# Two graph attention layers: the low half of the probabilities turned by the DMA engines, work moved between VectorE, ScalarE and GpSimd, and forty products of the identity in head 1

## The chip, the cores and the metric

The kernel runs on all 8 cores of one Trainium2 chip, one batch element per core, with no traffic between cores. A core has TensorE (PE in the profile, its weight loads PEld), VectorE (DVE), ScalarE (ACT), GpSimd (POOL), and SyncE (SP), whose queue issues the DMAs of the kernel before. The time is that of the slowest core in device microseconds, and the number that counts is the median of the runs. All rows are of core 2, the slowest of the profiled execution.

## The reference

```python
def _L0_gnn_ref(inp, adj, W1, W2, W3):          # dense layer
    h1, h2, h3 = inp @ W1, inp @ W2, inp @ W3
    e = jax.nn.leaky_relu(jnp.einsum('bnd,bmd->bnm', h1, h2), 0.2)
    e = jnp.where(adj[None] > 0, e, NEG_INF)
    return jax.nn.relu(jax.nn.softmax(e, -1) @ h3)

def _L1_gnn_ref(h, adj, W, a):                  # 4 heads of 64
    q = (h @ W).reshape(B, N, H, D)
    e = e_src[:, :, None, :] + e_dst[:, None, :, :]   # q.a_src, q.a_dst
    e = jnp.where(e >= 0, e, 0.2 * e)
    e = jnp.where(mask, e, NEG_INF)
    attn = jax.nn.softmax(e, axis=2)
    return jax.nn.elu(einsum('bijh,bjhd->bihd', attn, q))

x = layernorm(x + L0(x, adj, W1, W2, W3))
x = layernorm(x + L1(x, adj, W, a))
```

x is 8 x 2048 x 256 in fp32, adj 2048 x 2048 in int32. A core has 2048 rows, which are 16 tiles of 128.

## The kernel before, in words

**Dense layer.** For each row tile t (16 of them) TensorE makes the scores `e` in four banks of 512 columns. Scores and sums want more than fp16, so operands are split into a high and a low fp16 part and three products are summed: `make_e` is 24 products of 512 columns. VectorE adds the edge bias and takes the maximum (`mask`), applies the leaky ReLU in place (`leaky`, two halves), and makes the shift of the softmax. ScalarE takes the exponential of the whole tile (`exponentials`). TensorE turns the tile in 16 fp32 transposes (`turn_p`, four banks of four), ScalarE writes the fp16 high part of each turned bank (`high_pT`), VectorE the low part (`low_pT`), and `make_pv` sums high times high, high times low and low times high: 48 products of 257 or 256 columns. Then come the residual, the layer norm, and `turn_x1` and `make_q`, which make the second layer's q. On every second tile `make_y` prepares two further tiles' left operand.

**The order** is written out by hand, one program per engine, with semaphores between them. In the loop over t every engine works on two tiles: TensorE makes `e` of t+1 between the transposes of t. `probs` has two slots, one per tile. `e_ps` has three banks, so the fourth bank of a tile waits for its first `mask`. SP's queue loads, for every tile, two halves of `adj` and two of the turned `adj` (512 KB each), and each load waits for the work that frees its buffer (`bias_made`, `linked_full`). Everything behind a waiting load in that queue waits too.

**Between the layers** ScalarE and VectorE make the first masks of head 0 during the last dense tiles (`near_step`, `near_cut`, with `NEAR_STEPS` and `NEAR_CUTS` saying how many per tile). They need the row `s_near`, which goes over HBM (`spread_s`). One term of the weights of q is made by GpSimd in the start (`partition_all_reduce`, then a power), and `scale_w` waits for it on VectorE.

**Heads.** For head h and source tile j a mask (number n = 16h + j) says where source j attends. ScalarE makes a step function of it (`step`, 2048 columns, only 1024 for head 0, whose masks are made in a near and a far half), VectorE cuts it with the edges in two instructions (`cut`), and TensorE multiplies both parts of the mask with v for 16 target tiles: a near pass over the first 8 target tiles for all j, then a far pass over the other 8, each 512 products of 65 columns. The masks lie in a ring of 20. v is split in a high part (`high_part`, ScalarE) and a low part (`low_part`, VectorE). `TAKEN_AT` and the like say behind which mask VectorE takes the sums of a finished pass out of PSUM. The last pass runs in groups of target tiles (`GROUPS`, sizes 2, 2, 2, 1, 1), and behind each group come the last norm and the stores.

`keep_warm(n)` is n products of the 128 x 128 identity with itself, whose result nobody reads.

## Time and profile before

| | |
|---|---|
| median of 3 runs | 418.12 us (417.66 to 418.95) |
| profiled execution | 417.22 us, of which the span of its slowest core is 415.4 us |
| TensorE busy | 390.7 us, 94% |
| VectorE busy | 341.8 us, 82% |
| ScalarE busy | 276.7 us, 67% |
| chain that ended last | PE 40%, ACT 28%, DVE 14%, issue 9%, DMA 6% |
| DMA | 46.17 MB, mean 111 GB/s |

The 1.8 us between the span and the execution's time lie outside the first and the last instruction. Matmuls are pipelined, so the duration of one says little: the distance between starts in the timeline is what a product costs. A wait row says which engine's work ended the wait; waits of an engine that is not the bound cost nothing.

### The profile page before, as it was taken

Reading aid. Unit: us, or ns where it says so; the run is one execution under the profiler, and the core shown is the slowest. Engines: PE = TensorE matmul, PEld = TensorE weight load, DVE = VectorE, ACT = ScalarE, POOL = GpSimd, SP = SyncE. Lnnn points to the kernel's source line nnn. Section 1 sums busy time; section 2 is a strip of 40 time slices with the busy share of each in tenths; the row PEclk is TensorE's granted clock in tenths of the full one; section 3 lists DMA queues with packets and bytes.
Section 4 is the critical chain, followed back from the end, with each engine's and each line's share of the span. In section 5 each row is a group of like instructions: output and inputs, shape, how many; then the busy total and the mean of one; then the engine's idle time right before and its main releaser. Section 6 shows DMA issues by size and latency. Waiting matters only on the chain.

```text
span 415.4 us, 14055 instructions; the slowest of 8 cores (408.6 to 415.4 us)
## 1 busy us (share of the span) xinstructions
PE 390.7 (94%) x6189; PEld 328.3 (79%) x6189; DVE 341.8 (82%) x835; ACT 276.7 (67%) x318; POOL 31.8 (8%) x49
## 2 busy tenths in 40 slices
PE   8899989999999999979999989899897999999991
PEld 8756667678667776756787679899897999999991
DVE  2499698778887887758888878999988999978985
ACT  2525454655465646547776668799999999999153
POOL 0300000100110011001001111000000000000021
PEclk9999999999999999999999999899999999999997
DMA  7779556345643563474536312302002000000024
GB/s 193 219 171 301 130 159 204 72 147 189 200 126 90 194 204 82 173 200 105 164 140 204 105 35 75 106 5 105 5 3 89 18 5 3 6 3 5 3 68 141
DMA packets 16968, 46.17 MB, mean 111 GB/s; under 512 B 1597, under 2 KB 6922, under 8 KB 16522
## 3 DMA queue, kind: packets, MB, share of 16 engines
q1 hardware_dynamic: 16906, 45.27, 36.4%
q8 instruction: 48, 0.79, 0.8%
q14 instruction: 14, 0.11, 0.1%
HBM read 43.12 MB, written 2.14 MB: 109 GB/s over the span
## 4 chain that ended last, share of the span: by engine, by line
PE 40%; ACT 28%; DVE 14%; issue 9%; DMA 6%; POOL 1%; SPq 1%; POOLq 0%; DVEq 0%; ACTq 0%
ACT masks L1166 23%; PE e_ps L353 14%; PE out_ps L403 6%; PE out_ps L405 5%; PE out_ps L404 5%; PE pT_ps L388 5%; DMA probs<-xT 3%; PE x_ps L425 2%; DMA s_near<-s_first 2%; PE y_ps L336 2%; DVE probs L676 1%; ACT v L1196 1%; DVE pT_lo L709 1%; ACT grown L1202 1%; DVE masks L1267 1%
## 5 line engine op out<-in xcount | busy, mean ns | idle before, releaser
L1085 PE MATMUL acc<-v,masks 128*128 128x65 f16 x4096 | 136.4, 194 | 4.8 <-DVE masks L1269 3.4
L1085 PEld LDWEIGHTS acc<-v,masks 128*128 128x128 fp8e4 x4096 | 135.4, 98 | 5.8 <-DVE masks L1269 4.1
L1166 ACT ACTIVATE masks<-probs,d_huge 128x2048 fp8e4<-128x2048 f32 (+1 forms) x64 | 108.5, 1773 | 0.0
L531 ACT ACTIVATE pT_hi<-pT_ps 128x512 f16<-128x512 f32 x64 | 38.2, 597 | 69.9 <-PE pT_ps L388 69.7
L403 PE MATMUL out_ps<-h_hi,pT_hi 128*128 128x257 f16 x256 | 70.6, 276 | 5.0 <-DVE pT_lo L709 5.0
L405 PE MATMUL out_ps<-h_hi,pT_lo 128*128 128x257 f16 x256 | 69.9, 273 | 0.0
L404 PE MATMUL out_ps<-h_lo,pT_hi 128*128 128x256 f16 x256 | 69.5, 271 | 0.0
L676 DVE CUSTOM_DVE_ANT_0 probs<-e_ps,edge_bias 128x512 f32<-128x512 f32 x64 | 43.6, 683 | 12.7 <-PE e_ps L353 12.7
L709 DVE TENSOR_TENSOR pT_lo<-pT_ps,pT_hi 128x512 f16<-128x512 f32 x64 | 43.8, 685 | 9.9 <-ACT pT_hi L531 9.9
L1267 DVE SCALAR_TENSOR_TENSOR masks<-masks,adjT 128x512 int32<-128x512 int32 (+1 forms) x80 | 46.2, 578 | 6.9 <-ACT masks L1166 6.9
L353 PE MATMUL e_ps<-xT_hi,y_hi 128*128 128x512 f16 x128 | 48.5, 379 | 0.8 <-DVE bankmax L676 0.8
L353 PE MATMUL e_ps<-xT_lo,y_hi 128*128 128x512 f16 x128 | 48.5, 379 | 0.0
L353 PE MATMUL e_ps<-xT_hi,y_lo 128*128 128x512 f16 x128 | 48.5, 379 | 0.0
L1269 DVE TENSOR_TENSOR masks<-masks,adjT 128x512 int32<-128x512 int32 (+1 forms) x80 | 46.3, 579 | 0.0
L702 DVE SCALAR_TENSOR_TENSOR probs<-probs 128x1024 f32<-128x1024 f32 x32 | 38.9, 1216 | 0.0
L388 PE MATMUL pT_ps<-ident,probs 128*128 128x128 f32 x256 | 38.4, 273 | 0.4 <-ACT probs L523 0.4
L388 PEld LDWEIGHTS pT_ps<-ident,probs 128*128 128x128 f32 x256 | 30.8, 141 | 7.2 <-ACT probs L523 1.2
L523 ACT ACTIVATE probs<-probs,shift 128x2048 f32<-128x2048 f32 x16 | 32.0, 2002 | 6.2 <-DVE probs L702 6.1
L403 PEld LDWEIGHTS out_ps<-h_hi,pT_hi 128*128 128x128 f16 x256 | 24.8, 97 | 11.7 <-DVE pT_lo L709 6.8
L511 ACT ACTIVATE adjT<-adjT_in 128x1024 fp8e4<-128x1024 int32 x32 | 33.5, 1046 | 0.0
L404 PEld LDWEIGHTS out_ps<-h_lo,pT_hi 128*128 128x128 f16 x256 | 25.3, 99 | 4.2
L405 PEld LDWEIGHTS out_ps<-h_hi,pT_lo 128*128 128x128 f16 x256 | 24.7, 97 | 3.6
(146 smaller groups left out, 499.3 us busy)
## 6 DMA issues: line engine op xcount, KB each, us to landing
adj_in<-adj SPq DMA_DIRECT2D x32, 512.0 KB, 7.9
adjT_in<-adj_turned SPq DMA_DIRECT2D x32, 512.0 KB, 6.0
probs<-s_rows SPq DMA_DIRECT2D x3, 1024.0 KB, 5.3
probs<-xT SPq DMA_DIRECT2D x4, 512.0 KB, 11.1
x_all<-x SPq DMA_DIRECT2D x1, 2048.0 KB, 21.1
out<-x_all SPq DMA_DIRECT2D x16, 128.0 KB, 1.9
q<-w SPq DMA_DIRECT2D x2, 256.0 KB, 8.6
s_near<-s_first SPq DMA_DIRECT2D x1, 512.0 KB, 7.2
```

The lines of the kernel that those rows point to most:

```text
L353: ins = nc.tensor.matmul(e_ps[:, n % E_RING, :], y[:, slot, k, row:row + P], xt[:, bank, k, :], start=(i == 0), stop=(i == 3 * KC - 1))
L388: ins = nc.tensor.transpose(pT_ps[:, c % 2, m * P:(m + 1) * P], probs[:, t % 2, j * P:(j + 1) * P], ident[:])
L403: nc.tensor.matmul(out_ps[:, 0:C + 1], w_hi, h3_hi[:, j, :], start=(j == 0), stop=False)
L404: nc.tensor.matmul(out_ps[:, 0:C], w_hi, h3_lo[:, j, :], start=False, stop=False)
L405: ins = nc.tensor.matmul(out_ps[:, 0:C + 1], w_lo, h3_hi[:, j, :], start=False, stop=(j == NT - 1))
L676: nc.vector.tensor_tensor_reduce(out=probs[:, t % 2, cols], in0=e_ps[:, n % E_RING, :], in1=edge_bias[:, cols], scale=1.0, scalar=-3e38, o ...
L702: nc.vector.scalar_tensor_tensor(out=probs[:, t % 2, cols], in0=probs[:, t % 2, cols], scalar=ALPHA, in1=probs[:, t % 2, cols], op0=ALU.mu ...
L709: nc.vector.tensor_tensor(pT_lo[:, n % PT_RING, :], pT_ps[:, c % 2, :], pT_hi[:, n % PT_RING, :], ALU.subtract).then_inc(pT_lo_full, 1)
L1085: ins = nc.tensor.matmul(into, weights, v[:, h % 2, j, m, l], start=(first and unit == m == l == 0), stop=True, skip_group_check=True)
L1166: nc.scalar.activation(masks[:, slot(NT * h + j), 0, cols], s_row, ACT.Relu, bias=d_huge[:, h, j:j + 1], scale=HUGE, saturate=False).then_ ...
L1267: nc.vector.scalar_tensor_tensor(out=mask_words[:, slot(NT * h + j), 1, words], in0=at, scalar=EDGE_BITS, in1=edges, op0=ALU.bitwise_xor, ...
L1269: nc.vector.tensor_tensor(at, at, edges, ALU.bitwise_and).then_inc(full, 1)
```

## The change

It does the following, and each part can be found in the diff.

- **The split comes before the turn.** VectorE casts the exponentials to fp16 (`split_high`) and subtracts (`split_low`), each in two halves of 1024 columns. TensorE turns the high part in fp16 (`turn_p`), ScalarE copies it (`high_pT`), and the DMA engines turn the low part (`turn_low`: 2 DMA transposes of 128 x 1024 fp16, 256 KB each, per tile, from SP's queue, into a ring of 3, `LOW_RING`). `make_pv` becomes `make_pv_high` (32 products) and `make_pv_low` (2 sets of 8). `low_pT` is gone.
- **`probs` is no longer double.** One slot holds the fp32 tile, the other its two fp16 parts, so `mask` of tile t+1 waits for `split_low` of tile t.
- **The leaky ReLU** moves from VectorE to ScalarE (`Prelu`, two halves, and the row maximum's), and the exponential is made in two halves.
- **The start**: x is loaded in four quarters instead of once, `scale_w` of VectorE stands ahead of tile 1's shift and tile 2's edge bias instead of behind them, with two of its steps on ScalarE (`extended_w`), and casts of xT are in another order.
- **s_near** is made at the beginning of tile 9's iteration, where it stood in its middle, and SP sends it at that point.
- **Heads**: the high part of v of heads 1 to 3 is a casting DMA from GpSimd's queue (3 of 128 x 2080); masks 5, 10 and 27 (`OWN_STEPS`) are stepped by VectorE; `TAKEN_AT` and its kin are other numbers; the high part of v comes first in memory; head 0's first three masks are multiplied with the high part before the low part is there (`sum_first`); the last pass has groups of 3, 3 and 2 tiles; the last two tiles are normalised by VectorE.
- **Filler**: eight products of the identity ahead of each mask 11 to 15 of head 1's near pass (`keep_warm_beside(8)`).

```diff
-NEAR_STEPS = {10: (0, 1), 11: (2, 3), 12: (4, 5, 6), 13: (7, 8), 14: (9,), 15: (10, 11, 12), 16: (13, 14)}
-NEAR_CUTS = {14: (0, 1), 15: (2, 3, 4, 5)}
+NEAR_STEPS = {10: (0, 1), 11: (2, 3), 12: (4, 5), 13: (6, 7), 14: (8,), 15: (9, 10, 11), 16: (12, 13)}
+NEAR_CUTS = {11: (0,), 12: (1, 2), 13: (3, 4), 14: (5,)}
...
+            def turn_low(t, half):
+                n = 2 * t + half
+                sp.wait_ge(p_lo_full, n + 1)
+                if n >= LOW_RING:
+                    sp.wait_ge(pv_made, n - LOW_RING + 1)
+                sp.dma_start_transpose(pT_lo[:, n % LOW_RING], p_lo[:, half * N // 2:(half + 1) * N // 2]
+                                       ).then_inc(pT_lo_full[half], 16)
...
+            for t in range(NT - 1):
+                if t == S_PART_AT[0]:
+                    store_s(0)
+                load_turned_edges(2 * t + 2)
+                if t == S_PART_AT[0]:
                     spread_s(0)
+                if t + 3 < NT:
+                    for half in range(2):
+                        load_edges(t + 3, half)
+                turn_low(t + 1, 0)
+                if t < NT - 2:
+                    load_turned_edges(2 * t + 3)
+                turn_low(t + 1, 1)
+                if t < 3:
+                    load_x(t + 1)
...
-                    ins = nc.tensor.transpose(pT_ps[:, c % 2, m * P:(m + 1) * P], probs[:, t % 2, j * P:(j + 1) * P], ident[:])
+                    ins = nc.tensor.transpose(pT16_ps[:, c % 2, m * P:(m + 1) * P], p_hi[:, j * P:(j + 1) * P], ident16[:])
...
+            def leaky(t, half):
+                cols = slice(half * N // 2, (half + 1) * N // 2)
+                act.wait_ge(masked_full, NB * t + (half + 1) * NB // 2)
+                nc.scalar.activation(p_f32[:, cols], p_f32[:, cols], ACT.Prelu, alpha=ALPHA).then_inc(leaky_full, 1)
...
+                nc.vector.tensor_copy(p_hi[:, cols], p_f32[:, cols]).then_inc(p_hi_full, 1)
...
+                nc.vector.tensor_tensor(p_lo[:, cols], p_f32[:, cols], p_hi[:, cols], ALU.subtract).then_inc(p_lo_full, 1)
...
+        OWN_STEPS = (5, 10, 27)
-        GROUPS = (slice(0, 2), slice(2, 4), slice(4, 6), slice(6, 7), slice(7, 8))
+        GROUPS = (slice(0, 3), slice(3, 6), slice(6, 8))
-        TAKEN_AT = (13, 22, 31, 41, 48, 56)
+        TAKEN_AT = (13, 30, 35, 44, 51, 58)
...
+            def keep_warm_beside(n):
+                for _ in range(n):
+                    nc.tensor.matmul(acc[:, HALF - 1, 0:P], st.ident16[:], st.ident16[:], start=True, stop=True)
...
                     elif half == 0:
+                        if h == 1 and j >= NT - 5:
+                            keep_warm_beside(8)
                         pe.wait_ge(mask_full, n - NT + 1)
...
+            def high_part(h):
+                pool.wait_ge(values_full, 3 + h)
+                if h >= 2:
+                    pool.wait_ge(acc_made, 4 * (h - 1))
+                nc.gpsimd.dma_start(v[:, h % 2, 0], values[:]).then_inc(v_hi_landed, 16)
...
+                nc.vector.tensor_scalar(masks[:, slot(n), 0, cols], s_all[:, h % 2, cols], minus_d[:, h, j:j + 1], 2.0,
+                                        ALU.is_ge, ALU.mult, saturate=False).then_inc(own_step_full, 1)
```

The end of a dense tile on TensorE, before: the last products of `make_pv`, then the scores of the tile after next (`e_ps`).

```order
L403 MATMUL out_ps<-h_hi,pT_hi 128x257
L404 MATMUL out_ps<-h_lo,pT_hi 128x256
L405 MATMUL out_ps<-h_hi,pT_lo 128x257
L403 MATMUL out_ps<-h_hi,pT_hi 128x257
L404 MATMUL out_ps<-h_lo,pT_hi 128x256
L405 MATMUL out_ps<-h_hi,pT_lo 128x257
L403 MATMUL out_ps<-h_hi,pT_hi 128x257
L404 MATMUL out_ps<-h_lo,pT_hi 128x256
L405 MATMUL out_ps<-h_hi,pT_lo 128x257
L353 MATMUL e_ps<-xT_hi,y_hi 128x512 [waits masked_full,y_lo_full]
```

The same place in the changed kernel.

```order
L439 MATMUL out_ps<-h_hi,pT_hi 128x257
L440 MATMUL out_ps<-h_lo,pT_hi 128x256
L439 MATMUL out_ps<-h_hi,pT_hi 128x257
L440 MATMUL out_ps<-h_lo,pT_hi 128x256
L447 MATMUL out_ps<-h_hi,pT_lo 128x257 [waits pT_lo_full0]
L447 MATMUL out_ps<-h_hi,pT_lo 128x257 x7
L447 MATMUL out_ps<-h_hi,pT_lo 128x257 [waits pT_lo_full1]
L447 MATMUL out_ps<-h_hi,pT_lo 128x257 x7
L392 MATMUL e_ps<-xT_hi,y_hi 128x512 [waits masked_full,y_lo_full]
L392 MATMUL e_ps<-xT_lo,y_hi 128x512
L392 MATMUL e_ps<-xT_hi,y_lo 128x512
```

The low products have moved out of each group of three to the tile's end, where they wait for the two DMA transposes (`pT_lo_full0`, `pT_lo_full1`).

VectorE over the end of a dense tile, before: L702 is `leaky`, L709 `low_pT`, L655 the edge bias, and the reciprocal and the L676 rows behind it are the next iteration's.

```order
L683 TENSOR_REDUCE rowmax<-bankmax 128x1
L702 SCALAR_TENSOR_TENSOR probs<-probs 128x1024
L688 SCALAR_TENSOR_TENSOR topmax<-rowmax 128x1
L709 TENSOR_TENSOR pT_lo<-pT_ps,pT_hi 128x512
L749 TENSOR_TENSOR x1T_lo<-x_ps,x1T_hi 128x256
L696 TENSOR_SCALAR shift<-topmax 128x1
L702 SCALAR_TENSOR_TENSOR probs<-probs 128x1024
L709 TENSOR_TENSOR pT_lo<-pT_ps,pT_hi 128x512
L655 TENSOR_SCALAR edge_bias<-adj_in 128x1024 x2
L716 RECIPROCAL rden<-out_ps 128x1
L676 ISA probs,bankmax<-e_ps,edge_bias 128x512
L676 ISA bankmax 128x1
```

The same stretch in the changed kernel: L774 is `split_high`, L781 `split_low`, L731 the edge bias.

```order
L759 TENSOR_REDUCE rowmax<-bankmax 128x1
L820 TENSOR_TENSOR x1T_lo<-x_ps,x1T_hi 128x256
L731 TENSOR_SCALAR edge_bias<-adj_in 128x1024
L766 TENSOR_SCALAR shift<-topmax 128x1
L731 TENSOR_SCALAR edge_bias<-adj_in 128x1024
L774 CAST probs<-probs 128x1024
L781 TENSOR_TENSOR probs<-probs 128x1024
L774 CAST probs<-probs 128x1024
L781 TENSOR_TENSOR probs<-probs 128x1024
L787 RECIPROCAL rden<-out_ps 128x1
L752 ISA probs,bankmax<-e_ps,edge_bias 128x512
L752 ISA bankmax 128x1
```

The leaky ReLU and the four `low_pT` are gone, and four splits stand at the tile's end, directly ahead of the next tile's first `mask`.

Head 1's near pass on TensorE in the changed kernel, masks 10 to 13: L1175 is `sum_tile` (L1085 before), L1164 the filler.

```order
L1175 MATMUL acc<-v,masks 128x65 [waits mask_full]
L1175 MATMUL acc<-v,masks 128x65 x31
L1164 MATMUL acc<-ident 128x128 x8
L1175 MATMUL acc<-v,masks 128x65 [waits mask_full]
L1175 MATMUL acc<-v,masks 128x65 x31
L1164 MATMUL acc<-ident 128x128 x8
L1175 MATMUL acc<-v,masks 128x65 [waits mask_full]
L1175 MATMUL acc<-v,masks 128x65 x31
L1164 MATMUL acc<-ident 128x128 x8
L1175 MATMUL acc<-v,masks 128x65 [waits mask_full]
```

Before, the L1085 rows of that pass follow one another; now eight products stand ahead of the wait for each mask from 11 on.

## Rows read from the trace of the kernel before

**Rows 1.** Stages by windows: span, busy time by engine, clock, DMA share, GB/s.
```profile
45.90:62.08 16.18, 13.97 (x99) 9.72 (x98) 13.99 (x36) 6.95 (x11) 1.15 (x2) 1.00 0.57 140
62.08:159.68 97.60, 97.60 (x721) 73.08 (x720) 79.33 (x193) 53.58 (x83) 8.26 (x13) 1.00 0.50 152
159.68:172.80 13.12, 13.12 (x98) 9.75 (x96) 10.94 (x27) 6.87 (x13) 1.28 (x2) 1.00 0.52 162
172.80:189.96 17.16, 14.74 (x110) 10.87 (x109) 11.31 (x29) 9.39 (x14) 1.28 (x2) 1.00 0.55 154
...
230.85:244.67 13.82, 13.60 (x99) 9.62 (x96) 11.18 (x30) 8.22 (x13) 1.42 (x2) 1.00 0.34 103
244.67:254.15 9.48, 8.50 (x75) 7.44 (x74) 7.61 (x21) 7.60 (x16) 2.03 (x3) 1.00 0.18 58
...
282.90:407.00 124.10, 119.31 (x3703) 118.28 (x3699) 112.98 (x240) 109.31 (x76) 3.06 (x3) 1.00 0.09 29
```

**Rows 2.** ScalarE in tile 10's iteration, in time: start, us, what, idle before.
```profile
184.09 1.15 ACT L1166 ACTIVATE masks<-s_near,d_huge 128x1024 fp8e4<-128x1024 f32 x1 [5.71 <-DMA s_near<-s_first]
```

**Rows 3.** Waits in 262 to 400 us: total us, times, longest.
```profile
DVE masks L1267 <- ACT masks L1166: 6.9, 12, 1.1
...
PE acc L1085 <- DVE masks L1269: 3.4, 6, 0.7
...
PE acc L1085 <- issue: 1.4, 1, 1.4
```

**Rows 4.** VectorE in the last group, in time.
```profile
409.48 0.22 DVE L1321 TENSOR_TENSOR sums<-acc,s_more 128x65 f32<-128x65 f32 x1
...
412.72 0.41 DVE L1488 TENSOR_SCALAR x_all<-x_all,hmeanvar,hrstd 128x256 f32<-128x256 f32 x1 [0.67 <-POOL hrstd L1256]
```

**Rows 5.** TensorE in time: a set of four fp32 transposes and its follower.
```profile
106.71 0.60 PE L388 MATMUL pT_ps<-ident,probs 128*128 128x128 f32 x4
107.14 0.38 PE L353 MATMUL e_ps<-xT_hi,y_hi 128*128 128x512 f16 x1
```

**Rows 6.** TensorE in time: identity products at either clock.
```profile
254.15 3.40 PE L313 MATMUL pT_ps<-ident 128*128 128x128 bf16 x58
...
262.84 3.18 PE L1074 MATMUL acc<-ident 128*128 128x128 bf16 x30
```

**Rows 7.** Groups by form: total us, mean ns of one, idle before.
```profile
L709 DVE TENSOR_TENSOR pT_lo<-pT_ps,pT_hi 128x512 f16<-128x512 f32 x64 | 43.8, 685 | 9.9 <-ACT pT_hi L531 9.9
...
L702 DVE SCALAR_TENSOR_TENSOR probs<-probs 128x1024 f32<-128x1024 f32 x32 | 38.9, 1216 | 0.0
...
L523 ACT ACTIVATE probs<-probs,shift 128x2048 f32<-128x2048 f32 x16 | 32.0, 2002 | 6.2 <-DVE probs L702 6.1
```

**Rows 8.** VectorE's cast in the start, in time.
```profile
6.68 0.43 DVE L789 CAST w_hi<-q 128x512 f16<-128x512 f32 x1 [4.70 <-DMA q<-w]
```

**Rows 9.** DMA issues: count, KB each, median us from issue to landing.
```profile
adj_in<-adj SPq DMA_DIRECT2D x32, 512.0 KB, 7.9
...
s_near<-s_first SPq DMA_DIRECT2D x1, 512.0 KB, 7.2
...
edgeless_row<-edge_rows SPq DMA_DIRECT2D x1, 256.0 KB, 3.3
```

**Rows 10.** GpSimd in the start, in time.
```profile
48.29 0.59 POOL L291 TENSOR_TENSOR scale<-square_sum,minus_half 128x1 f32<-128x1 f32 x1 [14.05 <-issue]
```

**Rows 11.** VectorE: the first mask of tile 2, in time.
```profile
50.92 0.67 DVE L676 CUSTOM_DVE_ANT_0 probs<-e_ps,edge_bias 128x512 f32<-128x512 f32 x1
```

**Rows 12.** TensorE in the heads, in time.
```profile
301.30 12.39 PE L1085 MATMUL acc<-v,masks 128*128 128x65 f16 x384
...
321.30 15.58 PE L1085 MATMUL acc<-v,masks 128*128 128x65 f16 x484
...
338.12 13.40 PE L1085 MATMUL acc<-v,masks 128*128 128x65 f16 x416
```

**Rows 13.** ScalarE in the heads, in time.
```profile
308.81 13.35 ACT L1166 ACTIVATE masks<-probs,d_huge 128x2048 fp8e4<-128x2048 f32 x7
```

More of the change, by code:

```diff
@@ L118, in build_dense @@
         y_lo = sb("y_lo", [P, 2, KC, YN], F16)
+        pT_lo = sb("pT_lo", [P, LOW_RING, NT // 2, P], F16)
+        p_f32 = probs[:, 0]
+        p_hi = probs[:, 1].bitcast(F16)[:, 0:N]
+        p_lo = probs[:, 1].bitcast(F16)[:, N:2 * N]
         q_rows = q.rearrange("p t h e -> p t (h e)")
@@ L819, in vector_program @@
             low_h3(6)
+            for half in range(2):
+                split_high(0, half)
+                split_low(0, half)
             for t in range(NT - 1):
```

555 lines of the change are left out of this document (313 added, 242 removed).

## The prediction

> **What bounds the kernel now.** I read the stages by windows first [rows 1]. In the stretch from 62.08 to 159.68 us, seven dense tiles, TensorE is busy 97.60 of 97.60 us: it is the bound. VectorE has 79.33, ScalarE 53.58, and the DMA engines are at half. A tile without make_y, tile 9 (159.68 to 172.80), takes 13.12 us. Four of the seven hold a make_y: (97.6 - 3 x 13.12) / 4 = 14.56. Tile 1 (45.90 to 62.08) takes 16.2 for a work of 13.1. Tile 10 (172.80 to 189.96) takes 17.2 for a work of 14.6: ScalarE stood 5.71 us at a near step until s_near had come over HBM [rows 2]. Tiles 14 and 15 take 13.8 and 9.5.
>
> In the heads from 282.90 to 407.00 TensorE is busy 119.3 of 124.1 us [rows 1]. The waits there [rows 3] are 3.4 us in six for masks that VectorE cuts, which in turn waited 6.9 us for ScalarE's steps, and one of 1.4 us for nothing that the profile shows. Behind TensorE's last product the end is VectorE's: its last group starts 2.5 us late, at 409.48, because the group before isn't finished, and the last norm is at 412.72 [rows 4].
>
> **The change, part by part.** The sum is made against the profiled execution's 417.2 us, which is 0.9 under the median.
>
> *Turning in fp16.* Four fp32 transposes cost 107.14 - 106.71 = 0.43 us [rows 5]. Fp16 ones aren't in the trace. The nearest row is the identity product, the same 128 x 128 in a two-byte type: 3.40 us for 58, 0.059 each, 0.235 for four [rows 6]. The bounds are that and 0.43, no gain at all. I take the row. Per tile 4 x (0.435 - 0.235) = 0.8 us. Number and width of the other products of a dense tile stay: 32 + 16 is the 48 of before.
>
> *VectorE and ScalarE.* VectorE loses four low_pT (685 ns) and two leaky (1216 ns) [rows 7], and gets two casts and two subtractions of 1024 columns. The subtraction is priced as the leaky one, 1.15 from start to start. The cast: 0.43 for 512 [rows 8], so 0.6 to 0.8. That is 5.0 less for 3.7 more: 79.33 / 7 = 11.3 us becomes 10. ScalarE has 53.58 / 7 = 7.7 and gets two halves of Prelu, each priced as half an exponential of 2002 ns [rows 7]: 9.7. In tiles 10 to 14 two near steps of 1.1 come on top: 11.9 against 12.4 to 13.7 of TensorE. It fits, with little room. The order matters more than the sum, since probs is single now: mask of t+1 stands behind four splits of t. From a tile's start I follow it: fourth score bank ready at 5.7, mask 6.5, ScalarE's leaky half and maximum 8.9, shift 9.0, exponential halves 10.4 and 11.4, splits until about 13.9. TensorE's tile is 12.4 long, so the next first mask starts 1.6 into the next tile, where its scores come at 1.5. TensorE needs that mask's bank at 4.4. So this is hidden by 2.1 us of TensorE's own work; near cuts in tiles 11 to 14 use up to 0.6 of that.
>
> *The turned low part.* A tile's p_lo halves are ready at 12.2 and 13.9, their products come at 22.9 and 23.8: each DMA transpose has 10 us. The trace has none. In bytes they are a quarter of the 2 MB of edges. At 152 GB/s and a share of 0.50 [rows 1], that is 304 GB/s for all engines, the edges take 6.9 us of a tile, and at their rate a transpose takes 0.9. From above: s_near, 512 KB, lands in 7.2 us, edgeless_row, 256 KB and issued alone, in 3.3 [rows 9]. With X for one transpose the DMA engines need 6.9 + 2X. I take X = 2, between the ends and nearer to 0.9, since the landings hold a latency and other transfers beside the engines' own time: 10.9 of the mean 12.95, hidden, also behind the edge loads that stand ahead in SP's queue. At X over 3 they are the bound.
>
> One page of the Trainium skill, "VectorE: DVE Perf Modes", section "The three transpose paths", has 1309 ns for a 128 x 128 transpose through the DMA engines. A half has eight of these blocks; in series, by that figure, an estimate of 10.5 us each and 21 a tile, which speaks against the change. "DMA: Bandwidth & Descriptors", section "Latency and other measured facts", has 261 GB/s, and by that it would be an estimate of 1.0 us. No row here decides between the two.
>
> *Tiles 2 to 13:* 12 x 0.8 = 9.6, and tile 10's stall of 2.6 goes, since s_near starts half a tile earlier and lands in 7.2 us [rows 9]. Together -12.2. *Tile 14:* -0.8, and -0.4 for s_part's turn and a short wait. *Tile 15:* 9.48 with 1.1 us of waits and 0.9 from the transposes would be 7.5, but its two DMA transposes have only 5 us until they are wanted: nothing is lost at 3.3, 2.2 at 7.2 [rows 9]. I take 1: -1.2.
>
> *The start.* GpSimd's power comes at 48.29 and ends at 48.9 [rows 10]. Before, tile 1's shift and exponential stood ahead of it on their engines, and tile 2's first mask came at 50.92 [rows 11]. Now VectorE stands at scale_w until 48.9, and behind it come an edge bias and the shift (0.9), the first half of the exponential (1.0), a cast and a subtraction, and again a cast and a subtraction (1.75 each): tile 2's first mask at 54.9, which TensorE's fourth score bank waits for. 4 us late; tile 1's later waits in the kernel before (3.1 of its 16.2) overlap with that in part: +2.5. If GpSimd is earlier, each microsecond is won back; the ends are -2 and +5.
>
> *Heads.* A pass is 338.12 - 321.30 = 16.8 us for 528 products [rows 12], 1.05 per mask. ScalarE's whole step is 13.35 / 7 = 1.9 us [rows 13], and masks 27 to 33 are these seven, so mask 28's ends at 312.6. Up to mask 28 ScalarE loses a high part (2080 columns, priced like a step), two far steps of 1.05 and a whole one, gets one near step of 1.05, and a grow of 0.5 lies later: mask 28's step ends at 312.6 - 5.3 = 307.3, its cut by VectorE, with its own steps and with the sums moved behind mask 30, at 308.5 to 310.2. TensorE wants it at 301.3 + 12 x 1.05 = 313.9, or 312.5 if the 1.4 us pause doesn't come. So masks lead by 2 to 4 us and all 3.4 us of waits go. I count half of the 1.4. For the same reason nothing hides the filler: 5 x 8 x 0.059 = 2.3 us, all on the path. If masks were late by 0.5 each it would cost 0; both ends stay. Together -3.4 - 0.7 + 2.3 = -1.8.
>
> *The end.* The last group is one of 2 tiles, with VectorE free when TensorE ends. Its chain is the last one's 5.9 (409.48 to 415.4) and about 1 for the second tile: 6.9 behind TensorE instead of 8.4, -1.5.
>
> *Sum:* 2.5 - 12.2 - 1.2 - 1.2 - 1.8 - 1.5 = -15.4, so 401.8, and with the 0.9 of the median 402.7.
>
> **The rivals.**
> *A, the DMA transposes bind.* The gain of 15.4 over 14 tiles is 1.1 us each, so it is gone when 6.9 + 2X passes 12.95 + 1.1, at X = 3.6. At 3.3 they cost 8 and leave 410; at 5 it is (16.9 - 12.95) x 14 = 55 more, 458; at 7.2 it is 519. For it: tile 1 already has 0.57 of the DMA engines taken [rows 1], and no row shows a transfer that turns. Against: half of the engines' time is free and 10 us of time is given. The page with 1309 ns leads here.
> *B, waits for pT_lo or for edges here and there.* SP's queue is in order, and a transpose that waits for a split holds the edge loads behind it, whose landing is 7.9 of the 12.4 [rows 9]. 0.2 to 0.8 us a tile: 405 to 413.
> *C, the start isn't held.* x comes in quarters, so the DMA engines have less to do between 34 and 48, and if GpSimd's 14.05 us of issue [rows 10] hang on that, it is done earlier. With the filler hidden too: 396 to 399.
> *D, no change:* TensorE isn't the bound but ScalarE at its 11.9, or the fp16 transposes cost 0.43: without the 9.6 and with B it is 415 to 418.
>
> **How the numbers follow.** The forecast (398 to 407) has 0.54, A slower 0.10, B 0.18, C 0.15, D 0.03. The predicted time is 402.7. The range takes in B and C and leaves A out: 396 to 413. About 0.3% is what a measurement of this kernel can tell from no change; faster is forecast, B, C and a little of A and D, 0.87, same 0.02, slower 0.11.
>
> **What would show it.** Distance of tile starts 12.4 and 13.7; a set of four fp16 transposes 0.23; no wait of L447's products for a DMA between tiles 2 and 14; tile 10 without a stall; tile 1 longer than 16.2 with VectorE idle until about 49; the filler's rows with no idle time behind them at masks 28 to 31; TensorE's end to the span's end near 7. It is wrong if the DMA share is near 1 in the dense tiles, if tile starts stay 13 apart, or if ScalarE has no idle time from tile 10 on.

## The result, and where the time went

| | kernel before | changed kernel |
|---|---|---|
| time, median | 417.94 us (417.66 to 418.95, 4 runs) | 396.59 us (396.31 to 398.22, 4 runs) |
| ratio | | 0.9493, 95% interval 0.9463 to 0.9523 |
| span of the profiled execution, slowest core | 415.4 us | 394.9 us |

402.7 was predicted, in a range of 396 to 413. It became 6 us less, and the sum behind the 402.7 was wrong in more places than this difference shows. Some executions of every kernel are slower, at a lower granted clock on one half of the chip or both; the ratios leave them out, and of x_one_load, whose profiled execution was one, only the cores 2 to 5 are read. The first view is the stages of the changed kernel by windows, the answer to [rows 1]: tile 1; tiles 2 to 8; tile 9; tile 10; tile 14; tile 15; the heads from 270.35 on. The columns are the length, each engine's busy time with its instructions, the granted clock, the DMA share and GB/s.

```profile
core 6: us, PE busy (x) PEld busy (x) DVE busy (x) ACT busy (x) POOL busy (x), PEclk, DMA share, GB/s
49.28:63.20 13.92, 12.65 (x96) 8.92 (x97) 12.73 (x30) 10.53 (x17) 0.95 (x1) 1.00 0.76 217
63.20:155.53 92.33, 92.33 (x723) 66.88 (x721) 74.22 (x172) 66.59 (x110) 10.20 (x14) 1.00 0.84 217
155.53:168.08 12.55, 12.55 (x100) 8.99 (x97) 11.29 (x26) 8.99 (x16) 1.18 (x2) 1.00 0.72 149
168.08:181.75 13.67, 13.67 (x111) 10.04 (x109) 10.29 (x25) 11.37 (x19) 1.78 (x3) 1.00 0.97 282
220.95:233.91 12.96, 12.88 (x99) 9.00 (x97) 10.59 (x26) 10.96 (x18) 2.19 (x3) 1.00 0.62 123
233.91:242.73 8.82, 7.55 (x75) 6.49 (x72) 8.00 (x22) 5.65 (x12) 1.64 (x3) 1.00 0.56 121
270.35:386.30 115.95, 114.53 (x3743) 114.22 (x3740) 111.45 (x225) 99.48 (x67) 3.61 (x4) 1.00 0.14 40
```

TensorE is busy in all of tiles 2 to 10 (the windows from 63.20 to 181.75), and tile 10 is as long as any tile with a make_y, 13.67: its stall is gone. The DMA share has risen from 0.50 to 0.84. Next the rows that the steps of the prediction named: a set of four fp16 transposes, 65.79 to 66.01, is 0.22 us long, against 0.43 in [rows 5].

```profile
65.79 0.39 PE L425 MATMUL pT_ps<-ident,probs 128*128 128x128 f16 x4
66.01 0.38 PE L392 MATMUL e_ps<-xT_hi,y_hi 128*128 128x512 f16 x1
```

The new work by form (busy time and mean ns of one, then the idle time before it), the answer to [rows 7] and [rows 8]; and the DMA issues with the median landing in us, the answer to [rows 9]:

```profile
L781 DVE TENSOR_TENSOR probs<-probs 128x1024 f16<-128x1024 f32 x32 | 39.2, 1225 | 1.1
L573 ACT ACTIVATE probs<-probs 128x1024 f32<-128x1024 f32 x32 | 33.7, 1054 | 1.4 <-DVE bankmax L752 1.4
L774 DVE CAST probs<-probs 128x1024 f16<-128x1024 f32 x32 | 28.0, 875 | 4.5 <-ACT probs L585 4.4
```

```profile
q8 instruction: 49, 0.80, 0.9%
v<-values POOLq DMA_DIRECT2D x3, 520.0 KB, 5.4
pT_lo<-probs SPq DMA_TRANSPOSE x32, 4.7
```

The cast is 875 ns where 600 to 800 was said. A DMA transpose lands in 4.7 us and has about 10, and no row of this core's TensorE between tiles 2 and 14 waits for one. Of the other seven cores one does, once: core 3 stands 1.43 us for it at 138.66. The Trainium skill, "VectorE: DVE Perf Modes", section "The three transpose paths", has 1309 ns for a 128 x 128 block; eight of them in a row would be, by an estimate from that figure, 10.5 us. The trace doesn't agree with a half being eight such blocks one behind the other: it has 4.7 us for the whole half.

At the start GpSimd's power is earlier than in [rows 10]: it comes at 44.15, not 48.29, and VectorE stands 2.93 us for it.

```profile
44.15 0.59 POOL L330 TENSOR_TENSOR scale<-square_sum,minus_half 128x1 f32<-128x1 f32 x1 [8.40 <-issue]
44.77 0.15 DVE L844 TENSOR_SCALAR scale<-scale 128x1 f32<-128x1 f32 x1 [2.93 <-POOL scale L330]
49.28 0.39 PE L392 MATMUL e_ps<-xT_hi,y_hi 128*128 128x512 f16 x1 [1.47 <-DVE y_lo L715]
```

The largest part lies in the heads. Head 1's far pass, in one row of 484 products each, the changed kernel's behind the answer to [rows 12], which had 15.58 us for the same 484:

```profile
322.55 14.77 PE L1175 MATMUL acc<-v,masks 128*128 128x65 f16 x484
```

That is 30.2 ns from start to start of a product, where it was 31.9. One edit stands in the list of the change and has no term in my sum: v is stored as [part, tile, map, 65] and no longer as [tile, map, part, 65]. The rows show the same instruction and the same number of them, and I priced a pass at 16.8 us as before. It is 15.95.

Between the last product of tile 15 and the first of the heads TensorE needs 10.50 us (242.73 to 253.23) instead of 11.67 (254.15 to 265.82). The 30 identity products in front of the heads took 3.18 us [rows 6] and take 1.84 now. Their stretch before had a granted clock of 0.63, a mixture of the 1.2 and the 2.4 GHz level. One row of before and two of after:

```profile
262.00:266.00 4.00, 4.00 (x42) 3.85 (x40) 3.17 (x8) 2.09 (x5) 0.00 (x0) 0.63 0.05 12
```

```profile
249.00:253.00 4.00, 2.91 (x36) 2.69 (x37) 2.21 (x9) 4.00 (x9) 0.73 (x1) 1.00 0.00 1
251.55 1.84 PE L1160 MATMUL acc<-ident 128*128 128x128 f16 x30
```

But this is no effect of the change. It goes by core: in the kernel before the cores 1, 2, 3 and 6 have such a stretch there and the other four don't, and in the changed kernel the cores 0, 2 and 5 have one (core 0 shows 0.87 in 240 to 253 us). The slowest core was one with it before and one without it now.

At the end TensorE's last row starts at 386.34, and the last group of VectorE at 388.04, since the group of three before it isn't finished. The norms are at 391.89. The eight cores differ here. From the last product to the end it is 8.4 to 8.5 us on all of them in the kernel before, and in the changed kernel 7.3 us on the cores 1, 3, 5 and 7 and 8.4 to 8.8 on the others.

```profile
386.34 0.22 PE L1179 MATMUL acc<-mean_v,edgeless_row 128*128 128x65 f16 x2
388.04 0.28 DVE L1452 TENSOR_TENSOR sums<-acc,s_more 128x130 f32<-128x130 f32 x1
391.89 0.73 DVE L1622 TENSOR_SCALAR x_all<-x_all,hmeanvar,hrstd 128x256 f32<-128x256 f32 x2 [0.81 <-POOL hrstd L1353]
```

The sum of the profiled executions, stage by stage:

| stage | predicted | measured | from |
|---|---|---|---|
| up to the start of tile 2 | +2.5 | +1.1 | 62.08 to 63.20 |
| tiles 2 to 13 | -12.2 | -11.0 | 168.77 to 157.75 |
| tile 14 | -1.2 | -0.9 | 13.82 to 12.96 |
| tile 15 | -1.2 | -0.7 | 9.48 to 8.82 |
| tile 15 to the first product of the heads | 0 | -1.2 | 11.67 to 10.50 |
| heads, first to last product | -1.8 | -7.9 | 141.0 to 133.1 |
| behind the last product | -1.5 | 0 | 8.5 to 8.6 |
| sum | -15.4 | -20.5 | 415.4 to 394.9 |

These are two single cores, 2 and 6. By the medians of the eight cores tile 2 starts at 60.0 us before and at 59.6 now, so the +1.1 of the first line is one of the slowest cores. No run takes a part of the dense layer's change away: its 11.0 us are read from the rows of the transposes and of tile 10, and not shown by an experiment.

### The profile page after: what moved, and what is told of

Same layout as the page of the kernel before. It is cut to its first block, busy times and chain, and to the rows that moved or that the text cites. A ratio compares the mean times of both kernels' runs of the same rounds, so it can differ in the third digit from the quotient of the medians.

```text
span 394.9 us, 14299 instructions; the slowest of 8 cores (390.8 to 394.9 us)
## 1 busy us (share of the span) xinstructions
PE 371.4 (94%) x6229; PEld 308.3 (78%) x6229; DVE 330.3 (84%) x774; ACT 298.0 (75%) x375; POOL 36.6 (9%) x50
## 4 chain that ended last, share of the span: by engine, by line
PE 42%; DVE 29%; ACT 14%; issue 10%; DMA 3%; POOL 1%; SPq 0%; POOLq 0%; DVEq 0%; ACTq 0%
PE e_ps L392 16%; ACT masks L1271 10%; DVE masks L1374 6%; DVE masks L1372 6%; PE out_ps L447 6%; PE out_ps L439 6%; PE out_ps L440 5%; DMA q<-w2T 3%; PE x_ps L468 3%; PE pT_ps L425 3%; PE y_ps L375 2%; DVE values L1429 2%; DVE sums L1460 1%; DVE x_all L1490 1%; DVE x_all L1483 1%
## 5 line engine op out<-in xcount | busy, mean ns | idle before, releaser
L1175 PE MATMUL acc<-v,masks 128*128 128x65 f16 x4096 | 129.6, 193 | 2.3 <-issue 2.1
L1175 PEld LDWEIGHTS acc<-v,masks 128*128 128x128 fp8e4 x4096 | 128.6, 97 | 2.8 <-issue 2.6
L439 PE MATMUL out_ps<-h_hi,pT_hi 128*128 128x257 f16 x256 | 59.8, 274 | 0.9 <-ACT gat L601 0.9
L440 PE MATMUL out_ps<-h_lo,pT_hi 128*128 128x256 f16 x256 | 59.6, 273 | 0.0
L593 ACT ACTIVATE pT_hi<-pT_ps 128x512 f16<-128x512 f16 x64 | 37.9, 593 | 9.2 <-PE pT_ps L425 9.1
L781 DVE TENSOR_TENSOR probs<-probs 128x1024 f16<-128x1024 f32 x32 | 39.2, 1225 | 1.1
L585 ACT ACTIVATE probs<-probs,shift 128x1024 f32<-128x1024 f32 x32 | 35.0, 1151 | 1.8 <-DVE shift L766 1.8
L573 ACT ACTIVATE probs<-probs 128x1024 f32<-128x1024 f32 x32 | 33.7, 1054 | 1.4 <-DVE bankmax L752 1.4
L601 ACT ACTIVATE gat<-out_ps,rden 128x256 f32<-128x256 f32 x16 | 7.6, 474 | 35.4 <-DVE rden L787 35.4
L774 DVE CAST probs<-probs 128x1024 f16<-128x1024 f32 x32 | 28.0, 875 | 4.5 <-ACT probs L585 4.4
L447 PE MATMUL out_ps<-h_hi,pT_lo 128*128 128x257 f16 x256 | 31.6, 274 | 0.0
```

Of the source, the lines that this page charges most:

```text
L439: nc.tensor.matmul(out_ps[:, 0:C + 1], w_hi, h3_hi[:, j, :], start=(j == 0), stop=False)
L440: ins = nc.tensor.matmul(out_ps[:, 0:C], w_hi, h3_lo[:, j, :], start=False, stop=False)
L447: ins = nc.tensor.matmul(out_ps[:, 0:C + 1], pT_lo[:, (2 * t + half) % LOW_RING, m, :], h3_hi[:, j, :], start=False, stop=(j == NT - 1))
L585: nc.scalar.activation(p_f32[:, cols], p_f32[:, cols], ACT.Exp, bias=shift[:, t % 2:t % 2 + 1]).then_inc(probs_full, 1)
L593: nc.scalar.activation(pT_hi[:, n % PT_RING, :], pT16_ps[:, c % 2, 0:BANK], ACT.Copy).then_inc(pT_hi_full, 1)
L781: nc.vector.tensor_tensor(p_lo[:, cols], p_f32[:, cols], p_hi[:, cols], ALU.subtract).then_inc(p_lo_full, 1)
```

## What bounds the heads

Eight cores run the same program, and one number is steadier over them than any other: the time from the first product of the heads to the end of the core's span. It is each core's span less the start of its first product. This table has it for all kernels of this study but x_one_load; "pace" is the mean from start to start of products that wait for nothing.

| kernel | first product to the end, median of the cores (range) | pace |
|---|---|---|
| before | 149.8 us (149.2 to 150.2) | 31.9 ns |
| changed | 141.7 (140.1 to 142.2) | 30.2 |
| before_new_v | 150.0 (149.6 to 150.1) | 30.2 |
| scalar_high | 149.9 (149.8 to 150.0) | 30.2 |
| tile_v | 153.8 (152.5 to 155.4) | 31.8 |
| padded_v | 147.3 (145.7 to 151.2) | 30.3 |
| no_filler | 141.8 (140.1 to 144.4) | 30.2 |
| no_filler_again | 141.7 (140.0 to 146.3) | 30.2 |
| after_again | 141.7 (141.6 to 142.3) | 30.2 |
| filler_16 | 143.0 (141.7 to 143.7) | 30.2 |
| s_in_pieces | 150.8 (147.1 to 151.7) | 30.2 |
| low_twice | 141.8 (140.6 to 142.3) | 30.2 |
| scale_later | 141.2 (140.1 to 147.0) | 30.2 |

149.9 and 141.7 come back in kernels whose TensorE work differs, so TensorE alone doesn't set them. What does is seen in windows of before that the prediction didn't read: the heads to 318.40, to 372, and to 407.

```profile
265.82:318.40 52.58, 49.40 (x1523) 48.91 (x1522) 48.95 (x99) 51.95 (x39) 0.00 (x0) 0.99 0.12 43
318.40:372.00 53.60, 51.99 (x1617) 51.50 (x1614) 51.13 (x80) 53.60 (x31) 0.00 (x0) 1.00 0.07 24
372.00:407.00 35.00, 35.00 (x1098) 34.95 (x1094) 29.80 (x101) 20.21 (x24) 3.06 (x3) 1.00 0.11 34
```

ScalarE (the fourth of the busy times) is busy 105.55 of the first 106.18 us. TensorE (the first) has 101.4. By these shares ScalarE was the bound of the heads, and only from 372 on was it TensorE. No run takes work from ScalarE alone in the kernel before; before_new_v tests the other side, a faster TensorE. In the changed kernel the stretches are:

```profile
253.23:305.60 52.37, 50.89 (x1628) 50.48 (x1626) 50.86 (x100) 50.99 (x38) 1.15 (x1) 1.00 0.24 75
305.60:358.00 52.40, 51.58 (x1707) 51.46 (x1704) 52.05 (x84) 52.39 (x31) 1.09 (x2) 1.00 0.12 25
358.00:386.30 28.30, 28.30 (x942) 28.30 (x939) 25.59 (x81) 11.84 (x17) 2.53 (x2) 1.00 0.11 36
```

Now TensorE, VectorE (the third) and ScalarE are within 0.8 us of each other in each of the first two, and ScalarE has 115.2 us to do in the heads instead of 125.8: three high parts and three steps fewer.

## The experiments

Each kernel was timed against the kernel before on its own chip; kernels that are named together shared a chip. The changed kernel itself gave 0.9493 on one chip and 0.9551 on another, so differences of half a per cent between chips mean nothing.

**before_new_v.** The kernel before with the new order of v alone.

```diff
-        v = sb("v", [P, 2, NT, 2, 2, E], F16)
+        v = sb("v", [P, 2, 2, NT, 2, E], F16)
...
-                        ins = nc.tensor.matmul(into, weights, v[:, h % 2, j, m, l], ...
+                        ins = nc.tensor.matmul(into, weights, v[:, h % 2, l, j, m], ...
```

> The kernel before with one edit: the weighted values v are stored as [part, tile, map, 65] as in the changed kernel, not as [tile, map, part, 65]. Theory 1, the order of v in SBUF is why a product of the heads takes 30.2 ns from start to start after the change and 31.9 before: a pass that doesn't wait for masks (356.35 to 373.17 before, 16.8 us for 528 products) becomes 15.9, six such passes give 5.2 us, and the two passes whose end waits for masks give nothing, so 412 to 413.5. Theory 2, the faster products come from what else the change does (fewer steps on ScalarE, other places in SBUF of the masks): they stay at 31.9 ns and the time at 417 to 418.5.

Measured: 415.95 us against 415.54 (10 and 17 runs), ratio 0.9997 (0.9971 to 1.0022). The pace did what theory 1 says, the time what theory 2 says. The row of the pass, TensorE's waits in the heads, and ScalarE's stretches:

```profile
320.11 14.78 PE L1085 MATMUL acc<-v,masks 128*128 128x65 f16 x484
PE acc L1085 <- DVE masks L1269: 6.7, 8, 2.0
264.12:316.73 52.61, 48.48 (x1504) 47.35 (x1505) 49.56 (x100) 51.36 (x38) 0.00 (x0) 0.97 0.13 43
316.73:370.00 53.27, 49.97 (x1630) 49.50 (x1631) 50.31 (x79) 53.27 (x32) 0.00 (x0) 1.00 0.07 24
```

The faster products run into masks that aren't there yet: 6.7 us of waits where [rows 3] had 3.4, and the rest is lost at the end, whose groups wait for VectorE (10.2 to 11.3 us from the last product to the end, over 8.4 to 8.5 before). ScalarE is as full as ever. My own expectation of 412 to 413.5 had taken passes without a wait for passes with slack.

The granted clock is a rival here. Behind 300 us every core has one or two stretches of some 3 us at the 1.2 GHz level (0.83 in 350 to 360 us on core 2, after 8.33 busy us of the 10 before), and the kernel before has none on any core from 268 to 394 us. But cores with one stretch and cores with two end alike, at 149.6 to 150.1 us, so it isn't what sets the time.

**tile_v and after_again**, on one chip with no_filler_again and x_one_load. The reverse: the changed kernel with the old order of v, and the changed kernel unedited.

```diff
-        v = sb("v", [P, 2, 2, NT, 2, E], F16)
+        v = sb("v", [P, 2, NT, 2, 2, E], F16)[:].rearrange("p a t m l e -> p a l t m e")
```

> The changed kernel with v stored in the order of the kernel before, [tile, map, part, 65]; the high parts' DMA of heads 1 to 3 then writes pieces of 130 bytes. Theory 1, the order of v sets the products' pace: 31.9 ns again, a pass 16.8, so the heads are 6 to 7 us longer, and on top the pieces land in about 10 us and hold instructions as in the padded one (up to 9 more): 403 to 411. Theory 2, the gain on the heads comes from masks that are earlier: the pace is 30.2 as in the changed kernel.

> The changed kernel itself, unedited, as the measure for the other three on one chip. 0.949 of the kernel before, within 0.4%. If the ratio is 0.955 or more here, the differences between chips are as large as the edits of the last call.

Measured: tile_v 409.19 us, 0.9815 (0.9776 to 0.9853); after_again 398.24, 0.9551 (0.9511 to 0.9591). A row of 484 products is 15.57 us long again:

```profile
331.90 15.57 PE L1175 MATMUL acc<-v,masks 128*128 128x65 f16 x484
318.90 11.76 PE L1175 MATMUL acc<-v,masks 128*128 128x65 f16 x319 [2.16 <-issue]
v<-values POOLq DMA_DIRECT2D x3, 520.0 KB, 10.5
```

So the old order costs 11 us here and nothing in the kernel before. 4128 products (the 4224 of the eight passes without the 96 that `sum_first` puts in another order) at 1.64 ns more are 6.8 us of it. The other 4 go with the pauses of the second row: TensorE waits for nothing that the profile names, up to 3.5 us at a time, and 5.5 to 7.8 us in all on a core, where after_again has 1.3 to 3.7. They are longer when the high parts are moved in pieces of 130 bytes (12,336 packets in the place of 432, landing in 10.5 us instead of 5.4).

**padded_v**, on the chip of before_new_v. Rows of v are 66 elements long.

```diff
-        v = sb("v", [P, 2, 2, NT, 2, E], F16)
+        v = sb("v", [P, 2, 2, NT, 2, E + 1], F16)[:, :, :, :, :, 0:E]
...
-        sb("room", [P, 384], F32)
+        sb("room", [P, 320], F32)
```

> The changed kernel with each row of v padded from 65 to 66 elements, so that every product's moving operand starts on a multiple of 4 bytes. Theory 1, the 3 to 6 ns that every fourth or fifth product still takes on top of 29 come from rows that start at 2 bytes off a multiple of 4: all products at 29 to 29.5 ns, 3 to 5 us less, 391.5 to 393.5. Theory 2, the start's multiple doesn't matter: 30.2 ns as now and 396 to 397; the high parts' DMA of 130-byte pieces in place of whole rows lands later but isn't waited for.

Measured: 406.24 us, 0.9771 (0.9727 to 0.9815), and the pace is 30.25 ns in passes without a pause. The start's multiple of 4 bytes isn't what the order of v changes. The time is lost to the same pauses as in tile_v, 4.05, 2.81 and 1.97 us in the profiled core:

```profile
276.27 12.90 PE L1175 MATMUL acc<-v,masks 128*128 128x65 f16 x375 [4.05 <-issue]
v<-values POOLq DMA_DIRECT2D x3, 520.0 KB, 10.3
```

I had said that this DMA isn't waited for. By a semaphore it isn't.

**scalar_high**, on one chip with filler_16, s_in_pieces and low_twice. ScalarE makes the high parts of heads 1 to 3 again.

```diff
-            for h in range(1, H):
-                high_part(h)
...
+            def high_values(h):
+                act.wait_ge(values_full, 3 + h)
+                if h >= 2:
+                    act.wait_ge(acc_made, 4 * (h - 1))
+                nc.scalar.activation(v[:, h % 2, 0], values[:], ACT.Copy).then_inc(v_hi_landed, 16)
```

> The changed kernel with the high parts of heads 1 to 3 made by ScalarE (behind far step 7 and whole steps 33 and 49) in place of GpSimd's DMAs. Theory 1, these DMAs hold back chunks of instructions, and TensorE's pauses at 273 to 278 and at 341 us go: 1 to 2 us less, unless the three high parts of about 2 us on ScalarE come back as waits for masks. Theory 2, the pauses belong to the 1 MB loads of s_rows, which start at 257 to 272 and 301 us: they stay, and ScalarE's 2 us in front of the masks 27 to 31 add 0.5 to 2 us.

Measured: 403.84 us, 0.9696 (0.9656 to 0.9737). Neither theory had this size. The heads are back at the 149.9 of the kernel before on all eight cores, VectorE waits for ScalarE's masks as before the change, and TensorE for v and masks:

```profile
DVE masks L1380 <- ACT masks L1271: 7.8, 13, 1.2
PE acc L1175 <- DVE masks L1382: 2.5, 4, 0.9
PE acc L1175 <- DVE v L1443: 2.0, 1, 2.0
```

Three activations of some 2 us each cost 8.2. But this isn't the bound of the kernel before come back. ScalarE isn't full here: it has 119.5 us of work, where it had 125.8, and it stands 3.03 us itself ahead of the second high part, at 310.92, as VectorE's `values` are ready only at 310.84. Then VectorE waits for the masks behind it, makes its low part at 324.08, and TensorE waits for that: the order in which the engines wait for one another costs more than the work. The window:

```profile
305.60:326.50 20.90, 18.31 (x594) 18.02 (x590) 18.15 (x27) 17.87 (x11) 0.00 (x0) 1.00 0.12 47
```

Another 2 us are lost at the end, 10.6 to 10.9 us behind the last product. That both kernels have 149.9 is then a coincidence, or something that these rows don't show. The pauses at 273 to 278 us are nearly gone (0.8 at most), those at 257 to 263 are not.

**no_filler, no_filler_again, filler_16.** The last part of the title: without the 5 x 8 identity products, twice, and with 5 x 16.

```diff
-                        if h == 1 and j >= NT - 5:
-                            keep_warm_beside(8)
```

> The changed kernel without the 5 x 8 identity products in head 1's near pass. Theory 1 (the prediction's): nothing hides them, so 40 x 0.059 = 2.3 us less, 394.0 to 394.6. Theory 2, they fill waits for masks: no change, and TensorE's rows show idle time in front of masks 27 to 31 that adds up to 2.3. Theory 3, they keep TensorE's clock up or masks ahead: without them later passes wait, at or above 396.6.

> Once more the changed kernel without the 40 identity products, now beside the changed kernel on one chip. Theory 1, each filler product lies on the path: 2.3 us less than the unedited one. Theory 2, which the rows of the first look point to (without the fillers TensorE stood 1.0 to 1.7 us for VectorE's mask at 300 to 304 us, and longer where a chunk of instructions comes late): between 0.5 less and 0.5 more. Theory 3, the fillers keep TensorE from running into late instructions: 1 to 3 us more.

> The changed kernel with 16 identity products in place of 8 in front of each of the masks 27 to 31. Theory 1, every filler is on the path: 2.3 to 2.4 us more. Theory 2 (the fillers stand where TensorE would otherwise wait for masks and for instructions, which is worth about 1 to 2.5 us in all): the first 8 cost nothing and the second 8 cost 1.2 to 2.4.

Measured: without 0.9571 (0.9528 to 0.9615) on the chip of before_new_v; without 0.9578 (0.9546 to 0.9609) beside 0.9551 with them; with 16 it is 0.9608 (0.9568 to 0.9648) on the third chip. The rows with fillers show no idle time behind them, as the prediction said:

```profile
299.88 1.14 PE L1175 MATMUL acc<-v,masks 128*128 128x65 f16 x32
300.86 0.61 PE L1164 MATMUL acc<-ident 128*128 128x128 f16 x8
301.30 1.12 PE L1175 MATMUL acc<-v,masks 128*128 128x65 f16 x32
```

But without them TensorE stands at the end of the same pass, for a mask. This row is of core 3 of no_filler:

```profile
299.97 0.29 PE L1175 MATMUL acc<-v,masks 128*128 128x65 f16 x4 [1.67 <-DVE masks L1372]
```

The heads last 141.7 us with eight and with none, and 143.0 with sixteen. The first eight stand in time that the masks would have taken; of the second eight 1.3 of 2.4 us is seen. Theory 2 holds. That the fillers keep the clock up, theory 3, isn't excluded. From the place where they stood to 380 us, the clock falls on one core of each kernel without them (0.76 in 298 to 304 us on core 2 of no_filler_again, behind its wait of 1.66 us; 0.74 in 310 to 316 us on core 2 of no_filler, behind a pause), and on none of the 24 cores of the three kernels with them. The times don't show it: those two cores' heads are 141.6 and 144.4 us.

**s_in_pieces.** The 1 MB loads of s_rows are cut into eight, one behind the other.

```diff
+                for piece in range(8):
+                    rows, cols = slice(h * NT + 2 * piece, h * NT + 2 * piece + 2), slice(2 * P * piece, 2 * P * (piece + 1))
+                    if piece:
+                        sp.wait_ge(s_piece, 16 * (7 * (h - 1) + piece))
```

> The changed kernel with each 1 MB load of s_rows cut into eight of 128 KB, each of which waits until the one before has landed. Theory 1, a chunk of TensorE's instructions has to wait behind the load in the DMA engines, and a shorter piece is a shorter pause: the pauses of 0.3 to 2.6 us at 258 to 262, 273 to 278 and 303 to 308 shrink to a third, 1 to 2.5 us less. Theory 2, the pauses have to do with neither: the same time; if the pieces land too late for the first mask of head 1 (needed at about 278), more.

Measured: 407.16 us, 0.9787 (0.9749 to 0.9825). The pause at 257 to 262 us, which all eight cores of after_again have with 0.2 to 1.4 us, and five of the eight in the first profile of the changed kernel, is on none of the eight cores here. So it goes with the load.

What is held back are TensorE's instructions, as far as the traces can tell, and the place of the pauses shows it better than their time. Counted in products of TensorE from the first of the heads, identity products too, every pause of 0.15 us or more that has no releaser, up to 345 us, on every core of the changed kernel and of the eleven runs made from it, stands behind one of sixteen numbers: 255, 383, 510, 637, 765 and so on to 2812. From one to the next it is 128 or a multiple of it, within 2. The count is the same with 0, 40 and 80 identity products, so the pauses hang on the place in the stream and not on a mask or a time. In the kernel before and in before_new_v the numbers are 263, 390, 645, 773, 901 and 1796: another start, the same steps. 128 products with their weight loads are 256 instructions. The queue that the profile names instruction brings 0.80 MB in 49 packets, 16.3 KB each; if a packet holds 256 instructions, that is 64 bytes for each, an estimate from these counts alone. A run that changes only the way in which the instructions come wasn't made.

At which of these places TensorE stands goes with what the DMA engines carry just then. The price of the pieces was larger than the gain, 3.1 us for each of them, one after the other:

```profile
ACT masks L1276 <- DMA probs<-s_rows: 9.9, 1, 9.9
probs<-s_rows SPq DMA_DIRECT2D x24, 128.0 KB, 3.1
```

**low_twice.** Each DMA transpose of tiles 0 to 7 twice, both waited for.

```diff
+                if t < 8:
+                    sp.dma_start_transpose(pT_spare[:, half], p_lo[:, half * N // 2:(half + 1) * N // 2]
+                                           ).then_inc(pT_lo_full[half], 16)
...
-                pe.wait_ge(pT_lo_full[half], 16 * (t + 1))
+                pe.wait_ge(pT_lo_full[half], 16 * (t + 1 + min(t + 1, 8)))
```

> The changed kernel with each DMA transpose of the tiles 0 to 7 issued twice, the second into a spare tile, and both waited for. It prices X, the time that one transpose takes of all DMA engines. At X = 2 (the DMA share of 0.83 of a mean tile of 13.1 us is 10.9, less 6.9 for edges, for two) a tile needs 6.9 + 8 = 14.9: TensorE gets waits for pT_lo and the eight tiles take 14 us more. At X = 1.5 it is 12.9 and at most 3 us more. If the share only counts transfers that overlap, and X is 1 as the bytes say, nothing changes.

Measured: 412.66 us, 0.9889 (0.9853 to 0.9925), which is 14 to 16.5 us above the changed kernel's two ratios. The slowest core's waits from 60 to 180 us, and two windows:

```profile
PE out_ps L451 <- DMA pT_spare<-probs: 13.7, 6, 3.8
75.00:88.00 13.00, 9.04 (x64) 5.40 (x61) 9.33 (x21) 3.71 (x8) 1.28 (x2) 1.00 1.09 222
88.00:102.00 14.00, 9.71 (x60) 6.12 (x60) 6.71 (x10) 8.24 (x14) 1.12 (x1) 0.88 0.99 208
```

The DMA share is at 1 and TensorE at 0.7. Tiles 2 to 13 take 165.7 to 175.4 us on the cores, 157.7 without the second transposes (159.3 on core 3): 11.6 more in the mean. Six of the eight tiles with second transposes, 2 to 7, lie in that stretch, so it is 1.9 for each. With 6.9 + 4X = 13.1 + 1.9 that is X = 2.0, and X = 2.3 by the slowest core's 17.7. This is an estimate, since it takes the 6.9 of the edges from the kernel before, but it bears out the X of 2, and TensorE does wait as rival A says once the DMA engines are full. Where the gain ends, at X = 3.6 by the prediction, isn't measured. The second window's clock of 0.88 is a cost of these waits too.

**scale_later** (on the chip of before_new_v) and **x_one_load**, the two on the start.

```diff
-                if t == 0:
-                    scale_w()
...
                     low_y(makes_y(t))
+                if t == 0:
+                    scale_w()
```

> The changed kernel with VectorE's scale of w moved from behind the row maximum of tile 1 to behind y_lo, in front of tile 1's splits, so that shift and exponentials of tile 1 don't wait 2.9 us for GpSimd's power. Theory 1, this wait is the whole loss of the start: TensorE's idle times of 1.47 us (y_lo) and 1.26 us (x_all) in tile 1 go, 2.7 less, 393.7 to 394.3. Theory 2, something else stands behind it (the y product's own time, the exponentials): only part of it, 0.5 to 1.5 less, 395 to 396.2. Theory 3, w's high part on ScalarE then comes late for the first q product: no gain.

```diff
-                tiles = slice(quarter * NT // 4, (quarter + 1) * NT // 4)
+                tiles = slice(0, NT)
...
-                if t < 3:
-                    load_x(t + 1)
```

> The changed kernel with x loaded in one piece of 2 MB at the place of its first quarter, as the kernel before did. Theory 1, GpSimd's power is held by something that the DMA engines bring, and comes at 44.1 us instead of 48.3 because less x stands in front of it: it comes at 47 to 49 again, and tile 2 starts 1.5 to 3 us later, 398 to 400. Theory 2, the power's time hangs on its own code or on ScalarE's squares: it stays at 44 and the time at 396.6 to 397.5.

Measured: scale_later 399.61 us, 0.9605 (0.9574 to 0.9637), beside 0.9571 of no_filler; x_one_load 0.9618 (0.9575 to 0.9661), beside 0.9551 of after_again. Core 4 of x_one_load:

```profile
43.87 0.59 POOL L328 TENSOR_TENSOR scale<-square_sum,minus_half 128x1 f32<-128x1 f32 x1 [9.83 <-issue]
49.00 0.39 PE L390 MATMUL e_ps<-xT_hi,y_hi 128*128 128x512 f16 x1 [2.67 <-DVE y_lo L713]
```

With x in one piece tile 1 starts at 49.0 to 50.7 us on the cores 2 to 5, in after_again at 46.0 to 48.3 on all eight. So the quarters of x gain some 3 us at the start. It goes by GpSimd's power, as theory 1 says, though that comes at 43.9 to 45.6 us on these cores and not at 47 to 49. Wherever VectorE waits for the power, on three cores of the changed kernel, on four of after_again and on all of x_one_load, tile 1 starts 5.13 us behind it (43.87 and 49.00 above). On the other nine cores of the changed kernel's two profiles the power comes at 36.2 to 37.9 us and holds nobody. Why the power comes early on some cores stays open. In scale_later the hold is gone, tile 1 starts 15.1 us behind tile 0 on every core, where after_again has 15.1 to 16.7, and tile 2's start is at most 61 us. The whole is still no faster than no_filler on the same chip, where the changed kernel itself wasn't timed. Its slowest core had 7 us of unnamed pauses in the heads, but those are of one execution; why its timed runs don't show the gain stays open.

No kernel here beats the changed one. Without the fillers it is as fast, within the intervals.

## Why the prediction came out high

The time lies 0.6 us inside the lower end of the range and outside the forecast of 398 to 407. It is in rival C's bracket of 396 to 399. C's two conditions came in part (the start was held less, the filler was hidden), but the largest error, in the heads, stands in no rival. Against the sum, 8.7 us more came off in the start, in front of the heads and in the heads, and 3.5 less in the tiles and at the end. That the range held is in part luck.

- *Tiles 2 to 13, -12.2:* right in kind by the rows, 1.2 too much. The set of transposes is 0.22 as priced, tile starts are 12.55 and 13.67 apart (12.4 and 13.7 were said), and tile 10's stall is gone as a whole. The gain is 0.73 a tile instead of 0.8. Tile 13 has one wait of 0.23.
- *VectorE and ScalarE:* 10.6 and 9.5 us a tile, where 10 and 9.7 were said. The 0.6 of VectorE is the cast (875 ns) and the subtraction (1225), twice each a tile. It hides, as said: TensorE is busy in all of tiles 2 to 10.
- *The turned low part, X = 2:* borne out. The share of 0.84 of 13.19 us is 11.1 against 10.9, and low_twice gives 2.0 to 2.3. Rival B was there once, 1.43 us on core 3. The choice of 2 between 0.9 and 3.3 was a guess that came right.
- *Tiles 14 and 15, -2.4:* -1.6. Tile 15 doesn't wait for its DMA transposes at all; TensorE stands for gat (0.92) and x_all (0.35) instead.
- *The start, +2.5:* mis-sized, +1.1. The mechanism is there, scale_w holds VectorE, but 2.93 us and only until 44.8, not 48.9. The sign that I gave, tile 1 longer than 16.2 us, didn't come: it starts 3.4 us later (49.28 for 45.90) and takes 13.92. Rival C's first half was right in part.
- *Heads, -1.8:* the step that failed, for -7.9. It failed in three ways. A pass was priced at 16.8 us of TensorE, and the new order of v makes it 15.95. The masks' gain was counted only where TensorE waited, 3.4 us, while ScalarE was busy 105.55 of 106.18 us, so that what is taken from it counts until another engine is full. And the filler was counted as 2.3 because no idle time would stand behind it; it costs nothing. The order of v gives nothing alone; in the changed kernel, taking it back costs 11 us, and taking the high parts back costs 8.2. They are not to be added: they bear on engines that wait for one another.
- *The end, -1.5:* failed on the slowest core, 0. The last group's chain is 388.04 to 394.9 = 6.9 as said, but VectorE isn't free when TensorE ends: the group of three before it takes until 388.04, 1.7 us. On four cores the end is 7.3 us, 1.2 less than before, which is nearly what was said.
- *Not in the sum:* -1.2 in front of the heads, from the identity products' clock on these two cores. It isn't the change's.

## What to carry to other kernels

A wait tells what ended last at one place; only the busy shares of all engines in the stretch tell what bounds it. Ask for them for each stage, the heads here too, before an edit is priced by the waits that it removes. Where another engine is full, an edit that speeds up one gives nothing; once three engines are within 2% of each other, as in the changed kernel, taking it back costs all of it. So price the set and not its parts. A span that is the same over eight cores points to a bound, but not to which: scalar_high has the 149.9 us of the kernel before with 6 us less work on ScalarE. Before a difference is given to the change, see whether it is one between the two cores that are read. An edit that only changes the order of a tile in memory is still to be priced.
